# Convolution stage: scale and shift are put on columns ahead of the last quarter of the column transform

### What is the reference?

```python
def _gn(v, G=16, eps=1e-5):
    B_, H_, W_, C_ = v.shape
    g = v.reshape(B_, H_, W_, G, C_ // G)
    m = jnp.mean(g, axis=(1, 2, 4), keepdims=True)
    s = jnp.var(g, axis=(1, 2, 4), keepdims=True)
    return ((g - m) / jnp.sqrt(s + eps)).reshape(v.shape)
...
x = x + _L2_conv_ref(_gn(x), L2_conv_W, L2_conv_b)        # 7x7 depthwise, relu(y + b) * 2.25
x = x + _L3_conv_ref(_gn(x), L3_conv_R_real, L3_conv_R_imag)
# in layer 3, ahead of the mixing of modes:
xt = jnp.moveaxis(x, -1, -3)
xd = jsp_fft.dct(xt, type=2, axis=-1, norm='ortho')
xf = jnp.fft.rfft(xd, axis=-2, norm='ortho')
xtr = xf[..., :kX, :kY]
```

### What was edited?

The wait for the row of scale and shift, and the two multiplications that put it on columns, move from the end of TensorE's turn to step 31, between the convolution of channel 31 and the last quarter of the column transform. Their order is unchanged on all other engines.

```diff
@@ -1339,15 +1339,14 @@
                     if c == 27:
                         pe.wait_ge(sem["bn_read"], prev * NCG + NCG)
                         st.pe_mean(pe, ST, rowstat, lambda s: 0, sem["st_out"])
+                    if c == C - 1:
+                        pe.wait_ge(sem["st_in"], prev * 2 + 2)
+                        on_columns(pe, ST, rows4, one, sem["st_out"])
                     if c >= 28:
                         over_columns(prev, c - 28)
                     if c == 29:
                         pe.wait_ge(sem["st_in"], prev * 2 + 1)
                         st.pe_variance(pe, ST, rowstat, lambda s: 0, sem["st_out"])
-                if prev is not None:
-                    pe.wait_ge(sem["st_in"], prev * 2 + 2)
-                    on_columns(pe, ST, rows4, one, sem["st_out"])
-
             pe.wait_ge(sem["const_in"], NCONST * 16)
             pe.wait_ge(sem["setup"], 1)
             turns(pe, body)
```

### What did one profiled run look like?

The page is one execution under the profiler, slowest core; times in us unless marked ns, Lnnn a source line. Parts: engine busy times, 40 slices in busy tenths (PEclk is TensorE's granted clock), DMA queues, the critical chain, the costliest instruction groups (busy, mean ns, idle before and its releaser), DMA issues. The chain is left out here.

```text
span 7368.3 us, 113251 instructions
## 1 busy us (share of the span) xinstructions
PE 6345.0 (86%) x37856; PEld 4494.2 (61%) x37856; DVE 5711.6 (78%) x11641; ACT 4377.5 (59%) x7334; POOL 341.8 (5%) x307
## 2 busy tenths in 40 slices
PE   4999999998999999849999978999999999526887
PEld 2555555555555555547777756887787877424443
DVE  8999999999999999646677667777787776366665
ACT  4899988888889889912222215666665665101111
POOL 0000000000000000020000000000000000000101
PEclk9999999999999999969999989999999999668999
DMA  2222222222211121176676667777777777499999
GB/s 86 77 77 77 77 77 77 77 76 77 75 60 72 65 77 57 56 207 197 203 215 204 200 207 198 199 201 205 195 208 197 205 203 181 159 331 283 343 347 331
DMA packets 853784, 1189.70 MB, mean 161 GB/s; under 512 B 193492, under 2 KB 707908, under 8 KB 840244
## 3 DMA queue, kind: packets, MB, share of 16 engines
q1 hardware_dynamic: 757558, 931.23, 41.9%
q10 hardware_dynamic: 75776, 142.37, 6.7%
q0 software_dynamic: 19968, 110.24, 3.9%
HBM read 723.33 MB, written 460.39 MB: 161 GB/s over the span
## 5 line engine op out<-in xcount | busy, mean ns | idle before, releaser
L462 PE MATMUL a_PS<-a_H,a_band 128*128 128x448 f32 x5120 | 2125.3, 571 | 268.2 <-DVE a_H L564 185.3
L462 PEld LDWEIGHTS a_PS<-a_H,a_band 128*128 128x128 f32 x5120 | 993.1, 200 | 1243.6 <-issue 1024.3
L1303 PE MATMUL d_PS<-d_N,d_Bd 128*128 128x304 f32 (+1 forms) x4096 | 1070.1, 416 | 164.3 <-DVE d_X L1479 106.0
L377 ACT ACTIVATE a_L<-a_PS,a_eps 128x896 f32<-128x896 f32 x1024 | 1024.3, 1000 | 301.3 <-PE a_PS L462 300.5
L1479 DVE SCALAR_TENSOR_TENSOR d_X<-d_PS,d_X 64x304 f32<-64x304 f32 (+3 forms) x2048 | 919.1, 449 | 258.8 <-PE d_PS L1303 183.2
L1303 PEld LDWEIGHTS d_PS<-d_N,d_Bd 128*128 128x128 f32 x4096 | 781.3, 195 | 386.9 <-issue 152.6
L1402 ACT ACTIVATE d_N<-d_X,d_cf 128x37 f32<-128x37 f32 (+1 forms) x1536 | 699.8, 530 | 326.4 <-issue 186.5
L386 ACT ACTIVATE a_X<-a_L,a_alp 128x224 f32<-128x224 f32 x1024 | 820.1, 801 | 14.3 <-DVE a_L L573 14.3
L1153 DVE SCALAR_TENSOR_TENSOR c_XO<-c_PS,c_XC 128x192 f32<-128x192 f32 (+2 forms) x1504 | 444.6, 425 | 301.5 <-PE c_PS L1020 301.5
L571 DVE TENSOR_TENSOR a_L<-a_L 128x1792 f32<-128x1792 f32 x256 | 517.2, 2020 | 183.2 <-ACT a_L L377 183.2
L1650 DVE TENSOR_TENSOR e_OUT<-e_PS,e_X 112x228 f32<-112x228 f32 x1024 | 423.7, 546 | 233.6 <-DMA e_X<-tmp_x 131.6
(11 more groups left out here) (191 smaller groups left out, 8216.3 us busy)
## 6 DMA issues: line engine op xcount, KB each, us to landing
d_X<-tmp_x SPq DMA_DIRECT2D x256, 561.1 KB
a_X<-in_x SPq DMA_DIRECT2D x32, 3584.0 KB, 11.9
c_XC<-tmp_x SPq DMA_DIRECT2D x224, 512.0 KB, 4.5
tmp_x<-d_X SPq DMA_DIRECT2D x256, 400.8 KB, 8.9
tmp_x<-c_XO SPq DMA_DIRECT2D x192, 532.0 KB, 5.1
d_XR<-tmp_x ACTq DMA_DIRECT2D x256, 399.0 KB, 6.7
e_X<-tmp_x SPq DMA_DIRECT2D x64, 1596.0 KB, 18.0
tmp_x<-a_X SPq DMA_DIRECT2D x32, 3136.0 KB, 11.6
```

The costliest lines, as they stand in the source:

```text
L377: act.activation(out, PS[:, b0:b0 + 2, 0:2 * W], ACT.Ln, bias=eps[:, 0:1]).then_inc(sem["ln_done"], 1)
L462: last = pe.matmul(PS[:, 2 * (j % 2) + k, 0:2 * W], band[:, pos, :], Hb[:, u % 2, level, y1:y1 + HALF, :].rearrange("p y c -> p (y c)"), s ...
L1303: last = pe.matmul(PS[:, 2 * (c % 2) + k, 0:(b1 - b0) * NY], Bd[:, c * 2 + s, :], N2[:, c % 4, b0:b1, s:s + NY], start=(s == 0), stop=(s = ...
```

### What were the times without the change?

| | |
|---|---|
| time, median of 3 runs | 7375.92 us (7375.82 to 7377.97) |
| profiled execution, its own time | 7369.87 us |
| its span in the trace | 7368.3 us |
| busy: TensorE | 6345.0 us (86%) |
| busy: VectorE | 5711.6 us (78%) |
| busy: ScalarE | 4377.5 us (59%) |
| the pass of the change | from about 4406 to 6370 us of the span |

### What happened to the run time?

Change in run time: -0.35%.

The changed kernel takes 7348.31 us (median of 8 runs, 7334.97 to 7355.93) against 7375.75 us before (8 runs, 7369.16 to 7377.97): a ratio of 0.9965, 95% interval 0.9956 to 0.9974, so 27 us or 0.35% faster.

The account below looks back on a forecast made before the run. TensorE was taken to bound the convolution stage except while waiting for VectorE's addition, 106.0 us over 14 turns. Saving 2.9 us at each of 14 turn changes gave 41 us, hence 7335 us, range 7327 to 7364.

Parts of the forecast that it names:

- The main cause: At turn changes, VectorE's column copies wait 3.22 us for tiny multiplications behind the last quarter; TensorE later idles 8.10 us.
- TensorE's moved wait would be met already: Before the last convolution ends, scale and shift rows are written from 5197.28 for 0.35 us, so TensorE needn't wait.
- The last quarter would end where it ended: At the turn's end, the column transform's last quarter, 3.68 us long, keeps its end time despite the reorder.
- The prediction's own way to a slower time: TensorE's loop jump or ScalarE holds the turn; last-quarter results some 0.6 us later delay ScalarE: 7384 us, slower chance 0.03.
- VectorE would gain 3.2 us per jump: If the 6.09 us issue gap starts at VectorE's loop jump, its following work and TensorE's resumption move up 3.2 us.
- ScalarE would cap the turn at 2.9 us gained: ScalarE's unadvanced start on channels 4 and 5, at 5216.38, may limit each turn change to 2.9 us instead of 3.2.
- Fourteen turn changes: In the convolution stage, 14 turns with TensorE idle 106.0 us in all were each taken to gain 2.9 us.
- the forecast of 41: Gain over the convolution stage: 2.9 us per turn change for 14 of them, 41 us.

### Why was the prediction right, and where its sum was off?

The prediction was 7335 us, 7327 to 7364, with 0.83 for faster by over 0.2%. The kernel took 7348.31 us against 7375.75: inside the range, 13 us above its point. Below, "the 15 turns" is the time between the first and the last multiplication for the mean of the statistics in the pass of the change, 1731.4 us before and 1707.3 after. Twelve turn changes among them are jumps back of the hardware loop.

**The main cause, as forecast.** At the end of each turn VectorE had to wait 3.22 us for two tiny multiplications that TensorE ran only behind the last quarter of the column transform. VectorE's next turn could begin only after that, and after two channels TensorE waited for VectorE, idle 8.1 to 8.4 us per jump. With the multiplications ahead of the quarter the copies follow the last addition after 0.04 us. That this wait is the cause is shown twice. With the copies held back until the last quarter was done, and TensorE's new order kept, the time was that of the kernel before (ratio 1.0004, 0.9995 to 1.0014, the 15 turns in 1731.1 us against 1731.4). With TensorE's old order and only the copies moved into the next turn, the ratio was 0.9973 (0.9962 to 0.9985), the 15 turns in 1710.6 us.

**TensorE's moved wait would be met already: right.** In a turn of the changed kernel the row of scale and shift is written by 4842.06, and the multiplications that read it start at 4844.31, behind the last convolution.

**The last quarter would end where it ended: not quite.** It ended 2.55 us after the last addition (5203.48 against 5200.93) and now ends 3.28 us after it (4848.63 against 4845.35), since the tiny multiplications run ahead of it. The prediction's own way to a slower time had this as 0.6 us; the turns show no loss from it, since the wait for channel 4 ends some 14 us later.

**VectorE would gain 3.2 us per jump: too little, and by luck it didn't matter.** Its gap of issue at the jump (idle time in which it waits for nothing that the profile shows) was taken as fixed at 6.09 us. It shrank to between 2.6 and 2.9 us, so in the turns read here channel 2 starts 6 us earlier after the last addition (9.2 instead of 15.2 us). Channel 4 is bound by ScalarE either way. When the copies were held back the gap was 5.7 to 6.1 us again. The Trainium skill, page "Runtime: NRT & Kernel Launch", section "Instruction fetch mechanics", says that a taken branch whose target isn't in the sequencer's window has to wait for a DMA fetch of it. By that a gap at the jump is expected: the trace agrees that one stands there and that the transition ahead of the loop has none (before, 0.26 us from copy to next operation, 4626.59 to 4626.85); no run here shows the fetch itself, or why the gap is shorter when VectorE jumps earlier.

**ScalarE would cap the turn at 2.9 us gained: right in kind.** The 2.9 has no working behind it: the two times that the prediction compares, channel 4 ready at 5217.7 and wanted at 5217.1, lie 0.6 us apart, and 3.2 less 0.6 is 2.6. TensorE does wait for channel 4, 42.7 us in all at the twelve jumps. ScalarE reaches that channel only behind a reload that needs the last store landed, and that start is not fixed as the prediction had it: the reload goes out 13.9 to 14.3 us after the last addition, before it was 13.4 to 13.7. In the five turns in which channels 4 and 5 then had the full clock, 3.0 to 3.3 us were gained, a little more than the 2.9. With the reload moved behind channel 5 on ScalarE, the gap came back ahead of the row transform, 2.0 to 4.0 us, and the ratio was 0.9964 (0.9953 to 0.9975) against the change's 0.9965. So ScalarE's order is a small part of the cap. That the chain from the last addition by store, landing, reload and landing is the larger part follows from the waits in the traces; it was not shortened alone.

**What the sum left out: the clock.** A turn of the changed kernel's loop took 112.8 to 115.1 us. The difference lies in channels 4 and 5, which run at the granted clock that TensorE has after its gap. Three turns of the changed kernel (us, PE busy, PEclk, DMA share, GB/s):

```profile
4862.78:4868.58 5.80, 5.80 (x18) 0.71 0.93 221
4976.88:4983.65 6.77, 6.77 (x18) 0.60 0.89 243
5434.27:5438.38 4.11, 4.11 (x16) 1.00 0.98 260
```

At full clock (1.00, 2.4 GHz) the two channels take 4.11 us, with part of them at 0.50 (1.2 GHz) 5.80 and 6.77, and the turn's gain is 3.2, about 2.2 and 1.0 us. The kernel before paid for its clock too, but on channels 2 and 3, behind its idle 8.1 us (all engines' busy times, then PEclk, DMA share, GB/s):

```profile
5216.00:5220.00 4.00, 3.85 (x8) 2.86 (x9) 3.23 (x9) 2.71 (x6) 0.00 (x0) 0.50 1.05 323
```

Its channels 4 and 5 then had the full clock at every jump, and its turns were all alike (115.97 to 116.18 us). The change splits the gap in two and puts one part right ahead of channels 4 and 5, where the clock comes out differently from turn to turn. The Trainium skill, page "TensorE: Matmul & The Clock Gate", section "What's actually happening", says that the clock gate knows two states, set by how busy the engine has been, and that the moment of the change depends on where in a free-running window the work falls. By that rule equal turns can get unequal clocks, and the trace agrees so far: the order of work is the same in all of these turns, and the two channels' clock is between 0.60 and 1.00. Filling the gap with unused multiplications took the 15 turns from 1707.3 to 1697.4 us, and the mean gain of the twelve jumps from 2.30 to 2.91 us.

**Fourteen turn changes were counted, twelve gave something.** The number was that of the waits in a list, not that of the places where the gap occurs: two of the fourteen stand in the pass's first turn (5.0 and 2.2 us). Between the turns outside the loop VectorE has no gap of issue, TensorE did not wait for it, and there is nothing to win. The first of them lost 3.7 us (113.40 us between markers before, 117.12 after): VectorE's earlier additions let SyncE issue the next loads ahead of ScalarE's first reload instead of behind it. The timelines of the changed kernel, SyncE and then ScalarE:

```profile
4626.82 1.09 SPq L1249 DMA_DIRECT2D d_X<-tmp_x  x2
```

```profile
4627.89 2.04 ACTq L1360 DMA_DIRECT2D d_XR<-tmp_x  x4
...
4638.20 0.95 ACT L1370 ACTIVATE d_XP<-d_XR 112x888 f32<-112x888 f32 x1 [4.08 <-DMA d_XR<-tmp_x]
```

and of the kernel before:

```profile
4637.90 4.14 SPq L1249 DMA_DIRECT2D d_X<-tmp_x  x2
```

```profile
4636.54 2.40 ACTq L1361 DMA_DIRECT2D d_XR<-tmp_x  x4
```

From reload to first use it is 10.3 us after and 6.5 before (4643.03 - 4636.54). The order of the issues and the wait for the DMA are shown. That the loads in front made the reload late was not tried alone, but the other kernels agree: this turn took 113.1 us where the loads went out 1.2 us behind the reload (only the copies moved), 113.7 where they went out 0.2 us ahead of it (copies held back), and 116.0 where they went out 0.9 us ahead (filler). With the reload moved behind channel 5 it took 116.1 though the reload went out 0.1 us ahead of the loads; there the row transform ran at a low clock, 6.2 us instead of 3.7.

**The sum as measured.** Fourteen times 2.9 us made the forecast of 41. The twelve jumps gave 27.65 us, 2.30 each, the first transition -3.72 and the last two turns 0.16, together 24.1 us in the 15 turns. So of the 16.5 us too much, 5.8 are the two turn changes without a gap, 3.7 is the first transition, and 7.2 what the jumps gave too little, which fits the clock: with the gap filled they gave 2.91 us each. The measured 27 us of the whole hold the 24.1 and the scatter of the other passes.

### What carries over to other kernels?

A small result that another engine waits for belongs ahead of long work that is less urgent, above all at the end of a loop body: here a 3 us wait of the engine that jumps last delayed the whole next turn. To size such a gain, count only the turns in which the gap stands in the timeline, and follow the engine that is freed to the next thing that releases it; here a store, a reload and ScalarE ended the gain at some 3 us, and the clock left 2.3 of it. TensorE's remaining gaps have a second price, the multiplications at half clock behind them, which can change from turn to turn.

### What was not expected of the hardware?

- VectorE's gap of issue at the loop's jump lasts 2.6 to 2.9 us in the changed kernel, which jumps right behind its last addition, and 5.7 to 6.1 us with the same code behind the jump when the copies are held back and it jumps 3.5 to 4.4 us later. Over all traced kernels that jump at once it lies between 2.0 and 3.7 us. The cause is open.
- Six unused multiplications (twelve in the records, 3.23 us) in a gap of TensorE shorten a turn, to between 112.7 and 113.2 us in most cases, since what follows runs at 1.00 instead of 0.60 to 0.73 of the clock. Two turns still took 114.2 us: there VectorE's gap at the jump was 3.4 and 3.7 us, and the reload went out after 15.3 us instead of 13.8 to 14.1.
- The wait for ScalarE did not stand still. The last store landed 13.6 to 14.0 us after the last addition with the change and 13.1 to 13.4 before, though both kernels issue the stores from 1.4 us after it. The cause is open.
